# GNN, two layers: two operands moved to PSUM, and the looped node halves written out

**Profiler page.** The page is one execution under the profiler, slowest core; times in us unless marked ns, Lnnn a source line. Parts: engine busy times, 40 slices in busy tenths (PEclk is TensorE's granted clock), DMA queues, the critical chain, the costliest instruction groups (busy, mean ns, idle before and its releaser), DMA issues. The chain is left out here.

```text
span 1631.2 us, 41236 instructions
## 1 busy us (share of the span) xinstructions
PE 1154.4 (71%) x9856; PEld 668.4 (41%) x9856; DVE 1303.5 (80%) x2907; ACT 793.0 (49%) x2510; POOL 1176.7 (72%) x1191
## 2 busy tenths in 40 slices
PE   0687777777878888888888888633444447777776
PEld 0343333333334444444444444423333335555554
DVE  7899888988887899999999999845555557878787
ACT  4664454444444566666666666422222224444443
POOL 7757777777777777777777777177777777777760
PEclk9999899999999999999999999955555559999999
DMA  9321122222222233333434333311111113444442
GB/s 376 99 76 49 46 52 53 51 52 52 52 52 50 69 91 100 100 102 102 103 102 101 99 102 102 85 43 25 24 25 24 25 31 105 116 115 115 115 111 84
DMA packets 157759, 133.52 MB, mean 82 GB/s; under 512 B 29792, under 2 KB 130592, under 8 KB 156928
## 3 DMA queue, kind: packets, MB, share of 16 engines
q1 hardware_dynamic: 118016, 92.43, 18.3%
q0 software_dynamic: 37632, 38.61, 11.9%
q10 hardware_dynamic: 2048, 1.81, 0.4%
HBM read 106.64 MB, written 26.09 MB: 81 GB/s over the span
## 5 line engine op out<-in xcount | busy, mean ns | idle before, releaser
L482 POOL DMA_INDIRECT xx<-in_x,idx x740 | 734.3, 992 | 237.2 <-issue 213.0
L510 POOL DMA_INDIRECT xx<-y_dram,src_packed x392 | 398.4, 1016 | 159.6 <-issue 93.9
L749 DVE TENSOR_TENSOR agg<-agg,bank 128x65 f32 (+1 forms) x1568 | 338.5, 216 | 212.1 <-PE bank L1221 84.3
L558 ACT ACTIVATE xx<-xx,first 128x64 f32<-128x64 f32 x740 | 196.8, 337 | 318.0 <-DMA xx<-in_x,idx 318.0
L781 DVE TENSOR_TENSOR_SCAN xsxd<-masks,xsxd,bank 64x512 f32<-64x512 bf16 x195 | 250.7, 1286 | 52.8 <-PE bank L1183 47.4
L692 ACT COPY xsxd<-xx 128x64 f32 x784 | 133.9, 241 | 296.7 <-POOLq L516 186.3
L808 DVE TENSOR_TENSOR_SCAN runmax<-masks,runmax,bank 64x512 f32<-64x512 bf16 x195 | 247.8, 1271 | 22.6 <-PE bank L1207 20.3
L1200 PE MATMUL bank<-xsxd,wh 128*128 128x512 f32 x392 | 229.4, 668 | 0.5 <-DVE cols L868 0.4
L1207 PE MATMUL bank<-hid,w 128*64 128x512 f32 x392 | 214.9, 631 | 16.6 <-ACT mrow L576 16.6
L1221 PEld LDWEIGHTS bank<-onehot,mrow 128*64 128x64 f32 x3136 | 118.3, 139 | 201.0 <-DVE agg L749 168.0
L1183 PE MATMUL bank<-ident,xx 128*128 128x128 f32 x740 | 122.9, 290 | 103.7 <-ACT xx L558 101.0
(11 more groups left out here) (148 smaller groups left out, 1263.0 us busy)
## 6 DMA issues: line engine op xcount, KB each, us to landing
masks<-mask_dram SPq DMA_DIRECT2D x392, 64.0 KB
nodes<-in_x_pairs SPq DMA_DIRECT2D x49, 256.0 KB
y_dram<-nodes SPq DMA_DIRECT2D x49, 256.0 KB, 2.4
nodes<-y_dram SPq DMA_DIRECT2D x49, 256.0 KB
out<-nodes SPq DMA_DIRECT2D x49, 256.0 KB
xx<-in_x,idx POOLq DMA_INDIRECT x740
agg<-in_x_pairs SPq DMA_DIRECT2D x5, 2048.0 KB, 23.7
xx<-y_dram,src_packed POOLq DMA_INDIRECT x392
```

What stands on the lines that cost most here:

```text
L482: pool.indirect_dma_start(out=rows0(g, g % U)[:, s, 0:C], out_offset=None, in_=x, in_offset=bass.IndirectOffsetOnAxis(ap=idx[:, col:col + ...
L510: pool.indirect_dma_start(out=xx_all[:, at:at + C], out_offset=None, in_=y_rows, in_offset=bass.IndirectOffsetOnAxis(ap=idx1[:, 4 * g + s: ...
L558: last = act.activation(rows[:, s, C:2 * C], rows[:, s, 0:C], ACT.Copy, scale=first[:, bass.ds(g * S + s, 1)])
L749: dve.tensor_tensor(w, w, ps[:, s, :], ALU.add).then_inc(added, 1)
```

**Starting point.**

| | before |
|---|---|
| median of 3 runs | 1634.37 us (1633.80 to 1634.51) |
| profiled execution | 1634.07 us, span 1631.2 us |
| VectorE busy | 1303.5 us (80%) |
| GpSimd busy | 1176.7 us (72%) |
| TensorE matmul busy | 1154.4 us (71%) |
| ScalarE busy | 793.0 us (49%) |

**Task.**

```python
def reference(x, src, dst, gamma, beta, W1, b1, W2, b2, U, V):
    # layer 0: EdgeConv with batch norm and a maximum over each node's edges
    xn = (x - mean(x)) * rsqrt(var(x) + 1e-5) * gamma + beta
    feat = concatenate([xn[dst], xn[src] - xn[dst]], axis=-1)
    msg = relu(feat @ W1 + b1) @ W2 + b2
    agg = segment_max(msg, dst)
    x = layernorm(x + relu(where(isfinite(agg), agg, 0)))
    # layer 1: the self rows and the summed neighbours through two matrices
    agg = segment_sum(x[src], dst)
    return layernorm(x + relu(x @ U.T + agg @ V.T))
```

**Modification.** The output of layer 0's relu (`act_t`), which VectorE adds to the node rows, moves from SBUF to PSUM bank 5. The iota that layer 1's one-hots are compared with moves from SBUF to PSUM bank 3. So layer 1 has three banks left for windows: the first and the third group of a body have a bank each, the second and the fourth share bank 1, and TensorE waits, ahead of these two, until VectorE has added the windows of two groups before. The looped node bodies of both layers are written out on VectorE and TensorE; the loops of ScalarE and of the DMA queue stay.

```diff
--- before.py
+++ after.py
@@ -188,7 +188,7 @@
         nodes = sb("nodes", [P, 9 * DM])
         xt = [nodes[:, i * DM:(i + 1) * DM] for i in range(2)]
         in_t = [nodes[:, i * DM:(i + 1) * DM] for i in range(2, 4)]
-        act_t, res_t, sq = [nodes[:, i * DM:(i + 1) * DM] for i in range(4, 7)]
+        res_t, sq = [nodes[:, i * DM:(i + 1) * DM] for i in range(5, 7)]
         res = [nodes[:, i * DM:(i + 1) * DM] for i in range(7, 9)]
         extra = [nodes[:, i * DM:(i + 1) * DM].rearrange("p (s c) -> p s c", s=S) for i in range(9)]
         extra += [sb(f"extra{i}", [P, S, 2 * C])[:, :, :] for i in range(9, EXTRA)]
@@ -220,7 +220,6 @@
         j_i = sb("j_i", [P, 4], I32)
         j_col = sb("j_col", [P, 4])
         ones = sb("ones", [P, P], BF16)
-        iota1_sb = sb("iota1_sb", [P, P])
         iota1_i = sb("iota1_i", [P, P], I32)
 
 
@@ -232,12 +231,13 @@
         ps_sel = [b[:, 0:S * MW].rearrange("p (s m) -> p s m", s=S) for b in bank[3:5]]
         iota_p = bank[4][:, 320:320 + 2 * MW]
         ps_in = bank[5]
+        act_t = bank[5]
         ps_cen = bank[6:8]
         ps_cols = bank[3]
 
         W1N = P // 2
-        ps_win = [b[:, 0:S * W1N].rearrange("p (s m) -> p s m", s=S) for b in (bank[0], bank[1], bank[3], bank[4])]
-        iota1 = iota1_sb[:, :]
+        ps_win = [b[:, 0:S * W1N].rearrange("p (s m) -> p s m", s=S) for b in (bank[0], bank[1], bank[4], bank[1])]
+        iota1 = bank[3][:, 0:P]
         halves1 = pair[:, :].rearrange("p (h k) -> p h k", h=2)[:, :, 0:T // 2]
         ps_uv = bank[2]
 
@@ -1095,7 +1095,7 @@
             assert turned == dict(src=PREP_1, dst=PREP_2, cols=PREP_3, count=PREP_4, pick=PREP_5, all=PREP_STEPS), turned
             for it in range(NODES_FROM, NODES_FROM + NODES_HEAD):
                 body0(it)
-            with dve.Fori(NODES_FROM + NODES_HEAD, BODIES) as it:
+            for it in range(NODES_FROM + NODES_HEAD, BODIES):
                 body0(it)
             for g in range(G, G + DEPTH):
                 part0(g, g // U, g % U, stages(g))
@@ -1158,7 +1158,7 @@
                 body1(it, False)
             for it in range(NODES1_FROM, NODES1_FROM + NODES1_HEAD):
                 body1(it)
-            with dve.Fori(NODES1_FROM + NODES1_HEAD, BODIES - 1) as it:
+            for it in range(NODES1_FROM + NODES1_HEAD, BODIES - 1):
                 body1(it)
             body1(BODIES - 1, True, True)
             for g in (G, G + 1):
@@ -1342,7 +1342,7 @@
                 body0(it, no_nodes)
             for it in range(NODES_FROM, NODES_FROM + NODES_HEAD):
                 body0(it, nodes0)
-            with pe.Fori(NODES_FROM + NODES_HEAD, BODIES) as it:
+            for it in range(NODES_FROM + NODES_HEAD, BODIES):
                 body0(it, nodes0)
             for g in range(G, G + DEPTH):
                 part0(g, g // U, g % U, stages(g), nodes0)
@@ -1355,7 +1355,7 @@
                 pe.wait_ge(s_hot1, g + 1)
                 if reuse:
 
-                    pe.wait_ge(s_add1, (g - U + 1) * S)
+                    pe.wait_ge(s_add1, (g - (1 if u % 2 else U - 1)) * S)
                 windows(lambda s: xsxd[u][:, s * C:(s + 1) * C], hot1[u], ps_win[u], s_sel1, P // 2)
 
             def body1(it, nodes):
@@ -1365,14 +1365,14 @@
                         nodes(it - NODES1_FROM, u // 2 - 1)
 
             for g in range(U):
-                step1(g, g, 0, False)
+                step1(g, g, 0, g == U - 1)
             with pe.Fori(1, NODES1_FROM) as it:
                 body1(it, no_nodes)
 
             pe.wait_ge(s_wuv, 1)
             for it in range(NODES1_FROM, NODES1_FROM + NODES1_HEAD):
                 body1(it, nodes1)
-            with pe.Fori(NODES1_FROM + NODES1_HEAD, BODIES) as it:
+            for it in range(NODES1_FROM + NODES1_HEAD, BODIES):
                 body1(it, nodes1)
             for q in node_steps(Q1_IN, 1):
                 node_step(q, n1, 1)
```

**Estimate beforehand.** The prediction took GpSimd's gathers to bound layer 1's first half and VectorE its second. Its terms, 18 + 10 + 4 - 15, made a gain of 17 us, to 1617 us, range 1588 to 1640.

**Effect.** Slower: a run takes 0.92% more time than it did.

| | before | after |
|---|---|---|
| median of 3 runs | 1634.37 us | 1649.58 us (1648.53 to 1649.71) |
| ratio | | 1.0092, 95% interval 1.0069 to 1.0115 |
| profiled span | 1631.2 us | 1647.9 us |

The change made the kernel slower by 0.9%. The page of the changed kernel: its span, the busy times of the engines, and the chain of work that ended last, by line (share of the span).

A forecast was written before the change was run, and what follows sets the result against it.

The forecast's parts named there:

- The gathers of layer 1's first half: Layer 1 before node work joins: iota in PSUM ends the gathers' delay, 8 gathers 10.7 to about 9.9 us, saving about 18 us.
- Written-out loops in layer 0: Layer 0's node bodies: writing out the loop turns removes VectorE idle time, saving some 4 us.
- Written-out loops in layer 1's node stage: Layer 1's second half: writing out the turns removes about half a microsecond per body, some 10 us over 20 bodies.
- The shared bank: Layer 1's node stage: odd groups' window products wait for earlier adds, delaying node products; partly slack, charged 15 us.
- The strongest way to the other side: Node half: shared bank locks TensorE, ScalarE and VectorE at some 12.8 us a body, about 1640 us; slower overall given 0.20.

**Why the prediction was wrong.**

The forecast was a gain of 17 us, 18 + 10 + 4 - 15, to 1617 us; the kernel became 15 us slower, 1649.6 us.

The main cause: the change took a PSUM bank from layer 1's windows (the products that VectorE adds to the table `agg`), and the wait that this made necessary stands, in TensorE's program order, ahead of the node products. VectorE's residual sum needs those products and stands ahead of the adds that the wait is for. That closed a circle of 6.37 us for two groups, 7.97 us where TensorE's clock fell, and the node stage of layer 1 went from 305.9 to 349.8 us. With the node products put ahead of the wait and nothing else altered, that stage took 278.5 us and the kernel 1576.6 us instead of 1649.6; with the shared bank put alone into the kernel before, the kernel took 1682.9 us against 1636.4.

Point by point:

- The gathers of layer 1's first half, charged as 18 us to be gained because an iota in PSUM would no longer delay them: right, mechanism and size. 18.0 us were gained; the mean gather fell from 1036 to 944 ns.
- Written-out loops in layer 0, 4 us to be gained: about right for the loops, but the stage gained 9.2 us. A looped node body of layer 0 fell from about 20.6 to 20.3 us with the written-out code alone, some 5 us over 20 bodies, and to 20.0 with the whole change. The prediction gave the relu output in PSUM nothing. VectorE's own operation with it did stay as long (0.65 us against 0.66), but layer 0's gathers fell from 980 to 944 ns (560 to 1020 us) as layer 1's did; that this is the rest fits but was not isolated.
- Written-out loops in layer 1's node stage, 10 us to be gained: too small by themselves, and not to be had here. Written out alone, they brought that stage from 305.9 to 280.6 us, 25.3 us, a body from 11.69 to 10.33 us. Inside the circle they and the operands in PSUM together bring 3.7 us (353.5 us with the shared bank alone, 349.8 with the whole change): VectorE's idle time at the loop's turn falls where VectorE then has to wait for TensorE anyway.
- The shared bank, charged with 15 us: this is the step that failed. The prediction saw that TensorE's node products, ScalarE's work and the root behind them would all move by over 2.5 us, took most of that for slack, and worked the 15 us out from no row. In the kernel before, the last node product (L1261) was done only 1.9 to 2.4 us ahead of the sum that needs it (L883), less than the move. And the delay comes back: a later sum makes the adds later, and they hold TensorE's next window products, so the stage goes by the length of the whole turn. VectorE's sum waited for L1261 in 49 cases of 49 (48.4 us in all, before 5.9 us in 3). Put alone into the kernel before, the shared bank cost that stage 47.7 us; in the changed kernel, putting the node products ahead of the wait gave back 71.3 us.
- The strongest way to the other side, a lockstep at 12.8 us a body that ends near 1640 us, given too small a chance: this is what happened, and at full clock its 12.8 us were right (12.74). Its price was summed up wrongly: 25 bodies at 12.8 instead of 11.69 us cost 28 us, not over 35, and the 1640 us go with the 28 (and with the 18 and 4 us gained). The loss was greater because of what the prediction left out: TensorE is without work for 1.82 us in each turn, and in half of the 22 bodies that run without filling and draining its clock falls to 1.2 GHz for a part of a turn, which makes them 14.1 to 14.7 us. As an estimate, 25 bodies with 1.05 us more make 26 us, and 11 turns of 7.97 instead of 6.37 us another 18: together the 44 us of the stage.

The sum with the measured terms: -9.2 us before layer 1, -18.0 us in the first half of layer 1, +43.9 us in the node stage, +16.7 us in all.

GpSimd shows the same from its side: in the node stage of the changed kernel its gathers (L510) are held back by ScalarE's staging (L692, 55.0 us of idle time), and in the kernel with the node products first not at all. Groups by line, the changed kernel, 1321 to 1640 us:

```profile
L510 POOL DMA_INDIRECT xx<-y_dram,src_packed x179 | 168.9, 944 | 108.2 <-ACT xsxd L692 55.0 <-issue 46.5 <-DMA xx<-y_dram,src_packed 6.7
```

and with the node products first, 1345 to 1560 us:

```profile
L510 POOL DMA_INDIRECT xx<-y_dram,src_packed x159 | 150.2, 945 | 48.5 <-issue 44.2 <-DMA xx<-y_dram,src_packed 4.3
```

**What to carry to other kernels.**

Where a buffer is lost, the new wait costs by what stands behind it in the same engine's program order, not by the buffer: follow from the wait through that engine's next instructions to the engine that it waits for, and if the way closes, add up one turn from measured durations and compare it with the body. Here the durations for that sum stood in the trace of the kernel before: 2.88 us from the first node product to the end of the last (1516.88 to 1519.76), 2.73 us from the start of the sum to the end of the adds (1516.06 to 1518.79), and 0.6 us for one group's window products, so 6.2 us and the handovers, where half a body took 5.85. Moving the independent work ahead of the wait freed 71 us at the price of no bank. A gain and a loss in one change don't add: written-out code that was worth 25 us alone was worth at most 4 us once another circle bound the stage.

**What the runs showed of the hardware.**

- A turn of a hardware loop was dear on VectorE where it was the bound: 1.02 us of idle time at the turn against 0.36 us in written-out code, and 11.69 against 10.33 us a body with TensorE's loop written out too. The written-out code brought three times as many instruction packets on one queue (56 instead of 19); the kernel with it alone was nevertheless 29.6 us faster.
- One operand in PSUM instead of two in SBUF left the one-hot itself as long as before (0.68 to 0.69 us) but gave GpSimd 92 ns a gather in layer 1's first half.
- TensorE's granted clock in the node stage was lower where it paused longer ahead of the group that waited: 1.00 with pauses of mostly 0.8 us (node products first, 1345 to 1560 us), 0.98 with 1.2 to 1.7 us (before, 1380 to 1600 us), and 0.94 and 0.93 with 1.8 us (the changed kernel, 1321 to 1642 us, and the shared bank alone, 1360 to 1660 us).
